# Order and engine of the first group's loads in an adaLN and LoRA FFN kernel

**Profiler page.** How to read it: one execution, slowest core, us unless ns; L and a number is a source line. 1 busy time by engine, 2 the same in 40 slices (tenths; PEclk the granted TensorE clock), 3 DMA queues, 4 the chain that set the end, 5 groups by cost and what they waited for, 6 DMA issues and landing times.

```text
span 1139.1 us, 26314 instructions
## 1 busy us (share of the span) xinstructions
PE 1089.6 (96%) x7996; PEld 1048.2 (92%) x7997; DVE 552.1 (48%) x1591; ACT 454.0 (40%) x1262; POOL 4.6 (0%) x12
## 2 busy tenths in 40 slices
PE   6999889867999999999999999999999999999996
PEld 6788668657999999999999999999999999999996
DVE  5465454453554544544454545454535453545453
ACT  3333222242443444444444444343525353434342
POOL 0000000000000000000000000000000000000000
PEclk9999899978999999999999999999999999999998
DMA  8432595443333232223222322232322232232311
GB/s 290 164 114 81 166 281 186 150 112 94 91 87 78 76 76 73 72 81 79 74 68 76 75 79 72 74 83 62 89 65 79 63 81 74 71 79 73 77 32 29
DMA packets 118610, 109.03 MB, mean 96 GB/s; under 512 B 53650, under 2 KB 89746, under 8 KB 117566
## 3 DMA queue, kind: packets, MB, share of 16 engines
q1 hardware_dynamic: 110382, 88.61, 28.4%
q10 hardware_dynamic: 6928, 12.76, 3.0%
q0 software_dynamic: 1152, 5.64, 1.8%
HBM read 86.05 MB, written 20.88 MB: 94 GB/s over the span
## 4 chain that ended last, share of the span: by engine, by line
PE 89%; SPq 4%; DMA 3%; issue 2%; DVE 1%; ACT 1%; DVEq 0%; ACTq 0%
PE bank L767 43%; PE bank L824 25%; PE bank L614 4%; PE bank L616 4%; PE bank L615 4%; PE bank L799 4%; DMA bdn<-in_b_down 1%; DMA x_sorted<-x1o 1%; PE bank L737 1%; SPq L413 1%; PE bank L858 1%; PE bank L859 1%; SPq L403 1%; SPq L421 1%; SPq L440 1%
## 5 line engine op out<-in xcount | busy, mean ns | idle before, releaser
L767 PE MATMUL bank<-xt_hi,wg_hi 128*128 128x256 f32 x704 | 200.0, 284 | 3.0 <-DVE wu_lo L1185 1.9
L1589 DVE TENSOR_TENSOR sg<-sg,bank 128x256 f32<-128x256 f32 (+1 forms) x176 | 73.7, 419 | 264.4 <-ACT sg L1141 264.4
L767 PE MATMUL bank<-xt_hi,wu_lo 128*128 128x256 f32 x704 | 199.8, 284 | 0.0
L767 PE MATMUL bank<-xt_hi,wu_hi 128*128 128x256 f32 x704 | 199.8, 284 | 0.0
L767 PE MATMUL bank<-xt_lo,wg_hi 128*128 128x256 f32 x704 | 199.8, 284 | 0.0
L767 PE MATMUL bank<-xt_lo,wu_hi 128*128 128x256 f32 x704 | 199.7, 284 | 0.0
L767 PE MATMUL bank<-xt_hi,wg_lo 128*128 128x256 f32 x704 | 199.7, 284 | 0.0
L1141 ACT ACTIVATE sg<-bank 128x256 f32<-128x256 f32 (+1 forms) x176 | 67.3, 382 | 309.7 <-PE bank L799 309.7
L824 PE MATMUL bank<-w_hi,act_hi 128*128 128x274 f32 (+1 forms) x704 | 158.1, 306 | 0.0
L824 PE MATMUL bank<-w_hi,act_lo 128*128 128x274 f32 (+1 forms) x704 | 152.3, 298 | 0.0
L824 PE MATMUL bank<-w_lo,act_hi 128*128 128x274 f32 (+1 forms) x704 | 151.8, 297 | 0.0
(11 more groups left out here) (216 smaller groups left out, 1589.0 us busy)
## 6 DMA issues: line engine op xcount, KB each, us to landing
bst<-in_b_gu SPq DMA_DIRECT2D x128, 92.0 KB, 3.0
bst<-in_b_gu SPq DMA_DIRECT2D x128, 80.0 KB, 2.7
xs<-in_x SPq DMA_DIRECT2D x136, 64.0 KB, 2.1
x_sorted<-x1o ACTq DMA_DIRECT2D x34, 256.0 KB, 2.4
agu<-in_a_gu SPq DMA_DIRECT2D x128, 64.0 KB, 1.9
xo<-x_sorted SPq DMA_DIRECT2D x128, 64.0 KB, 1.8
out<-xo SPq DMA_DIRECT2D x124, 64.0 KB, 1.6
ad<-in_a_down SPq DMA_DIRECT2D x128, 48.0 KB, 1.8
```

Of the source, the lines that this page charges most:

```text
L767: return pe.matmul(dst[:, q * GT:(q + 1) * GT], w[k][:, c, cols], (xt_hi, xt_lo)[m][:, c, :], start=(at == 0), stop=False, skip_group_chec ...
L1589: dve.tensor_tensor(s, s, gu_bank[k][0:FW[f], GT:2 * GT], ALU.mult).then_inc(mul_done, 1)
```

**Timings so far.**

- profiled execution, own time: 1141.04 us
- its span: 1139.1 us
- granted TensorE clock, mean: 0.982
- TensorE / VectorE / ScalarE busy: 1089.6 (96%) / 552.1 (48%) / 454.0 (40%) us
- last matmul of the x1 tiles ends: 223.56 us
- SyncE issues the 8 x1 loads of group 0: 228.72 to 232.68 us
- ScalarE splits the 4 pieces of w_gate: 224.94 to 230.98 us
- VectorE splits the same 4 pieces: 226.41 to 233.36 us
- ScalarE starts the first xt_hi: 235.50 us
- first L767 matmul of group 0: 238.16 us
- ScalarE loads the table for Silu: 246.76 us, 1.28 us
- ScalarE waits for ad of group 0: 2.04 us, until 250.48 us
- ScalarE waits for w2(2): 11.00 us, until 267.18 us

**Reference program.**

```python
# layer 0; a = itok_B_3_7, one of 8 adapters for each sequence
y  = einsum('bsi,boi->bso', x, weight[a])
x1 = x + ffn0(y)                          # linear, so one 512x512 matrix for each adapter
# layer 1; l = itok_B_2_6, one of 16 LoRA adapters for each sequence
gate = x1 @ W_gate.T + 0.5 * (x1 @ A_gate[l].T) @ B_gate[l].T     # 512 -> 1376, rank 16
up   = x1 @ W_up.T   + 0.5 * (x1 @ A_up[l].T)   @ B_up[l].T
act  = silu(gate) * up
down = act @ W_down.T + 0.5 * (act @ A_down[l].T) @ B_down[l].T   # 1376 -> 512
out  = x1 + down @ W.T + b + softmax-gated expert terms of down
```

**Modification.** The first 8 x1 loads are divided: SyncE issues the 4 of the first tile, ScalarE the 4 of the second, after the third of its four w_gate pieces. `ad` of group 0 is loaded whole, in 8 transfers rather than 16, ahead of the second half of `bst`. The x1, agu and bst loads of group 1 are placed between the `w2` pieces, four at a time. ScalarE runs a Silu of one element before `split_xt(0)`.

```diff
@@ -396,10 +396,10 @@
                 sp.reg_load(into, table[0:1, bass.ds(g * GB, GB)])
                 return [sp.snap(r, min_val=0, max_val=n - 1) for r in into]
 
-            def load_agu(g, loras):
+            def load_agu(g, loras, which=range(GB)):
                 wait(sp, tail_hi_ready, g)
                 wait(sp, tail_lo_ready, g)
-                for j in range(GB):
+                for j in which:
                     sp.dma_start(agu[:, j, :], d["a_gu"][loras[j]]).then_inc(agu_loaded, 16)
 
             def load_b(g, loras, h, which=range(GB)):
@@ -413,10 +413,10 @@
                     sp.dma_start(bst[h][j * R:(j + 1) * R, :, :], d["b_gu"][loras[j]][:, :, c0:c0 + FHC[h]])\
                         .then_inc(bst_loaded[h], 16)
 
-            def load_x1(g, par, turn, slots=None):
+            def load_x1(g, par, turn, slots=None, which=range(GB)):
                 slots = slots or of_group(g, regs, slot_at, NSLOT)
                 wait(sp, out_stored[par], 16 * GB * turn)
-                for j in range(GB):
+                for j in which:
                     rows = (j % SPT) * SEQ
                     sp.dma_start(xo[par][rows:rows + SEQ, j // SPT, :], x1_sorted[bass.ds(slots[j] * SEQ, SEQ), :])\
                         .then_inc(x1_loaded[par], 16)
@@ -438,6 +438,10 @@
                 f0, f1 = ((0, FH[0]), (FH[0], FB))[h]
                 for j in range(GB):
                     sp.dma_start(ad[:, j, f0:f1, :], d["a_down"][loras[j]][:, f0:f1, :]).then_inc(ad_loaded[h], 16)
+
+            def load_ad_whole(loras):
+                for j in range(GB):
+                    sp.dma_start(ad[:, j, :, :], d["a_down"][loras[j]]).then_inc(ad_loaded[0], 16)
 
             def load_b2(g, loras):
                 wait(sp, mix_done, 2 * g)
@@ -552,7 +556,7 @@
             load_b(0, slots, 0, range(EARLY))
             for k in range(2):
                 sp.wait_ge(x1_stored[k], stored)
-            load_x1(0, 0, 0, at0)
+            load_x1(0, 0, 0, at0, range(SPT))
             load_b(0, slots, 0, range(EARLY, GB))
 
             def load_w2(f):
@@ -566,19 +570,19 @@
                 sp.wait_ge(w2_stored[k], 16 * ((FB + 2 + WO - 1 - k) // WO))
             load_w2(0)
             load_w2(1)
+            load_ad_whole(slots)
             load_b(0, slots, 1)
-            loras = of_group(0, lora_regs, lora_slot, NC2)
-            for h in range(2):
-                load_ad(0, loras, h)
-            sp.wait_ge(stage_lo, ST_W)
-            sp.wait_ge(stage_hi, ST_W)
-            load_x1(1, 1, 0)
             slots = of_group(1, slot_regs, lora_slot, NC2)
-            load_agu(1, slots)
+            at1 = of_group(1, regs, slot_at, NSLOT)
+            first, second = range(GB // 2), range(GB // 2, GB)
             for f in range(2, FB):
-                if f == FB - 2:
-                    load_b(1, slots, 0)
                 load_w2(f)
+                if f in (3, 4):
+                    load_x1(1, 1, 0, at1, (first, second)[f - 3])
+                elif f in (5, 6):
+                    load_agu(1, slots, (first, second)[f - 5])
+                elif f in (FB - 2, FB - 1):
+                    load_b(1, slots, 0, (first, second)[f - (FB - 2)])
             loras = of_group(1, lora_regs, lora_slot, NC2)
             for h in range(2):
                 load_ad(1, loras, h)
@@ -1041,6 +1045,17 @@
 
             for n in range(KC, ST_W):
                 split_weights(n, wg_hi)
+                if n == ST_W - 2:
+                    second_tile = [act.alloc_register(f"act_slot{j}") for j in range(SPT)]
+                    act.reg_load(second_tile, slot_at[0:1, SPT:2 * SPT])
+                    at = [act.snap(r, min_val=0, max_val=NSLOT - 1) for r in second_tile]
+                    act.wait_ge(xl_ready, last_tile + 2)
+                    act.wait_ge(tile_done, last_tile + 2)
+                    for k in range(2):
+                        act.wait_ge(x1_stored[k], last_tile * 8 + 16)
+                    for j in range(SPT):
+                        act.dma_start(xo[0][j * SEQ:(j + 1) * SEQ, 1, :], x1_sorted[bass.ds(at[j] * SEQ, SEQ), :])\
+                            .then_inc(x1_loaded[0], 16)
 
             def split_xt(g):
                 for u in range(2):
@@ -1086,14 +1101,17 @@
                 copy(b_hi[k][:, :, 0:FW[f]], bst[h][:, :, c0:c0 + FW[f]]).then_inc(b_hi_ready, 1)
 
             def split_ad(g, f, first):
-                if f in (0, FH[0]):
-                    act.wait_ge(ad_loaded[int(f > 0)], 16 * GB * (g + 1))
+                if f == 0:
+                    act.wait_ge(ad_loaded[0], 16 * GB * (g + 1))
+                elif f == FH[0]:
+                    wait(act, ad_loaded[1], 16 * GB * g)
                 wait(act, down_done, (g - 1) * FB + f + 1)
                 for u in range(2):
                     ins = copy(lora_cols(w2_hi, f, u), ad[:, u * SPT:(u + 1) * SPT, f, :])
                 ins.then_inc(ad_hi_ready, 1)
 
             act.wait_ge(stage_lo, ST_W)
+            act.activation(sg[0][0:1, 0:1], ident[0:1, 0:1], ACT.Silu)
             split_xt(0)
             act.wait_ge(order_ready, 7)
             split_agu(0)
```

**Estimate beforehand.** TensorE, busy 96% of the span, was taken as the bound, with only its gaps to win. The terms -9.0 - 1.0 - 0.1 + 0.4 = -9.7 us gave 1126.1 us, range 1123.8 to 1129.3.

**After the run.** New time over old: 0.9887, so faster.

| | before | after |
|---|---|---|
| time, median | 1135.89 us (4 runs, 1135.48 to 1137.58) | 1123.54 us (4 runs, 1123.30 to 1124.47) |
| ratio after / before | | 0.9887, 95% interval 0.9868 to 0.9905 |
| profiled execution, own time | 1141.04 us | 1124.47 us |
| its span | 1139.1 us | 1122.6 us |
| granted TensorE clock, mean | 0.982 | 0.987 |

The kernel became 12.35 us faster (1.1%).

What follows compares the result with a forecast made beforehand.

Steps and rivals of the forecast that it cites:

- the table load: Silu table on ScalarE, loaded ahead by the change: forecast to win 0.1 to 0.2 us.
- the first gap: TensorE's 10.7 us wait for group 0's x1 rows: hardly shrinks, first L767 0.3 to 0.5 us later, loss of 0.4.
- The gap behind w2(2) and its clock tail: TensorE's 6.3 us wait in L799 and the half-clock matmuls after it: both go, worth 9.0 us.
- the wait for ad: ad issued earlier, so ScalarE's 2.0 us wait goes, and about 1.0 of L799's remaining 1.4 us on TensorE.
- The order of events: SyncE reaches w2(2) near 248, buffer free near 250.5, piece lands near 253, ScalarE wants it after 255.
- three gaps: TensorE between x1 tiles and first group: the 10.7 us x1 wait, and two behind weight loads (L799, 7.7 us).
- the chain of the w_gate pieces: Last w_gate piece, its VectorE half and the Silu move about 2 us later, ending at 235.7; xt_hi began at 235.5.
- the big gap with ad: The 6.3 us gap behind w2(2) with its clock tail, 9.0 us, plus the wait for ad, 1.0 us.
- The forecast way to end slower: Loads between w2 pieces delay a later piece, making two gaps with clock tails, 9 us each: 1145 us; slower chance 0.02.

**Why the prediction was wrong, and what of it was right.**

The kernel became 12.35 us faster (1135.89 to 1123.54 us), and 9.7 us had been forecast. **The main cause is the order of SyncE's queue.** Before, 32 loads (ad in 16 transfers, then x1 and agu of the next group) stood between bst (LoRA B) and the third piece of the down weights, w2(2), so ScalarE waited 11.0 us for that piece and TensorE 6.3 us behind it, and then ran its matmuls at half clock. With the old order put back in the changed kernel, and all else kept, TensorE waited 6.4 us again and 10.0 of the 12.3 us came back in the trace; the timed runs, at 0.9982 of the kernel before against 0.9887, say the same. What the forecast had wrong is what the table load cost, 1.0 us and not 0.1, and the sign of the first gap.

- **The gap behind w2(2) and its clock tail, forecast 9.0 us, and the wait for ad (LoRA A of down), 1.0 us: right.** Together they measured 10.29 us in the traces: 0.98 of wait for ad, 6.30 of gap and 3.01 of clock tail and start-up. The order of events was as said: w2(2) goes out when its buffer is free, and ScalarE finds it there. The two moves of the order are coupled, which the forecast did not say: with only x1 and agu put back ahead of w2(2) the gap was 2.3 us and the clock did not fall, with only ad put back there was no gap there and 0.9 us of wait for ad.
- **The Silu's table load, forecast 0.1 to 0.2 us: wrong, and the largest error.** It measured 1.02 us: without the one-element Silu TensorE waited 1.06 us ahead of its third block again, as before. The load of 1.28 us stood between ScalarE's copy of LoRA B (b_hi) and the first Silu, and the product of that Silu held back the next block. The forecast gave no working for its 0.1 to 0.2 us; so little would have been lost only if the load had ended about when the first Silu's input was there, the sum that the LoRA product (`lora_b`) of block 0 completes. That was there earlier: before the change the two matmuls of `lora_b` of block 0 began at 246.56 us and those of block 1 at 247.41, while the load held the Silu until 248.06, 1.50 us after the first of them. With the table loaded ahead it was 0.49 us. The row that showed this was in the trace of before: TensorE's wait of 1.06 us for the Silu's product, which the forecast left out when it counted three gaps. The Trainium skill, in "ScalarE: Activation LUTs", section "What ACT_TABLE_LOAD costs", gives about 1283 ns for the load and about 1380 ns more for a drain at every switch. The trace agrees on the load (1.28 us); it shows no drain beside it, as b_hi ended at 246.75, the load ran from 246.76 and the Silu began at 248.06, and the measurement decides.
- **The first gap, forecast 0.4 us longer: wrong in sign, by 0.6 us.** It was 0.2 us shorter. The step that failed is the chain of the w_gate pieces: the last piece, VectorE's half of it and the one-element Silu were to move 2 us and end 12.2 us after the x1 tiles (235.7 in the trace of before). They ended 10.75 us after them, 0.9 us before the first high part of the transposed x1 (xt_hi) could start, so that chain stayed off the path. ScalarE's four issues were expected behind its third piece and began 0.6 us before that piece ended, so the last piece moved 1.5 us; VectorE, which had been behind ScalarE by 2.4 us at the end of the pieces, moved by only 0.7 (done 10.5 us after the x1 tiles in place of 9.8). The landing of x1 stayed on the path: with the issues divided they ended 1.9 us sooner after the x1 tiles, but took 2.8 us to land in place of 1.8. With all eight on SyncE again, and the Silu kept, the landings were back at 1.8 us (median), the first gate matmul came 14.48 us after the x1 tiles against 14.41, and all from the x1 tiles on took 903.25 against 903.29 us. Over all eight traces the five with divided issues had that matmul after 13.96 to 14.41 us and the three without after 14.48 to 14.61, a gain of 0.4 us in the mean, where the forecast had a loss of 0.4. The Trainium skill says in "DMA: Bandwidth & Descriptors", section "Rules for kernel authors", that spreading DMAs over the issuing engines saves only the time of issue, as all run on the same 16 DMA engines. The traces agree: 1.9 us of issue were saved, and landings 1.0 us longer took most of it back.
- **What was not in the sum: 0.68 us in the first two blocks of the group.** TensorE begins them at half clock after its wait of more than 10 us for x1. Before, the half clock lasted from 226.96 to 243.95 us, 17.0 us, after the change from 223.9 to 237.5, 13.6 us. No run ties this to the change: in the six other kernels it lasted about 13.6 us four times, with the old order put back among them, and 17 us twice. The stretch of these two blocks took 9.25 or 9.26 us in the three traces with 17 us and 8.31 to 8.84 in the five with 13.6. Why it is the one or the other stays open, and so does whether the 0.68 us also lie in the 12.35 us of the medians; in the two traces they are best taken as chance.

The errors, 0.9 for the table, 0.6 for the first gap, 0.3 for the big gap with ad, and the 0.7 of the clock, make up the 2.6 us (with 0.07 behind them) between 9.7 and the 12.26 of the traces. The range reached 2.3 us below the forecast, and all four fell to the same side. Without the 0.7 us of the clock the same sum would give about 1124.2 us, inside the range.

The forecast way to end slower, later w2 pieces held back by the loads between them, did not occur: after the change w2(4) to w2(8) each go out as soon as the buffer before them is split, and TensorE's blocks follow one another every 4.7 us.

**What to carry to other kernels.**

Read a queue that serves several engines as a list of deadlines: a load that nobody needs for long must not stand ahead of one that a busy engine waits for, and where several such loads stand ahead, moving some of them may remove most of the wait. A table load costs what stands behind it on its engine, so look at what waited for the first use of the function, not at the load's neighbours alone. Giving half of a burst of loads to a second issuing engine shortens the issue, but each transfer can take longer to land: of 1.9 us of issue time 0.4 us reached TensorE here.

**What the runs showed of the hardware.**

- The half clock after TensorE's wait for x1 lasted either about 13.6 or about 17.0 us in eight traces of nearly the same work, and the longer one cost 0.4 to 1.0 us in the first two blocks.
- A gap of 2.31 us left the clock at full; in gaps of 6.30 and 6.44 us it fell to half before TensorE went on. In one trace two waits of 0.41 and 1.06 us, close together, were followed by 3.4 us at half clock, which cost 1.5 us; in two other traces with the same two waits the clock stayed at full.
- ScalarE's load of the table for Silu took 1.28 us, with no other time lost around it. It began as soon as ScalarE's instruction before it had ended, at 246.76 us, while the matmuls that the Silu waits for were still running (246.56 to 247.01 us).
- Eight loads of 64 KB issued by two engines within 2 us had a median landing of 2.5 to 2.8 us in five traces, by one engine within 4 us of 1.8 to 1.9 us in three.
